# Four low-rank products side by side, a decay product in two column groups, and half of the context statistics on another engine

**Profiler page.** The page is one execution under the profiler, slowest core; times in us unless marked ns, Lnnn a source line. Parts: engine busy times, 40 slices in busy tenths (PEclk is TensorE's granted clock), DMA queues, the critical chain, the costliest instruction groups (busy, mean ns, idle before and its releaser), DMA issues.

```text
span 275.8 us, 4010 instructions; the slowest of 8 cores (270.1 to 275.8 us)
## 1 busy us (share of the span) xinstructions
PE 253.0 (92%) x1466; PEld 172.7 (63%) x1466; DVE 199.2 (72%) x349; ACT 111.6 (40%) x194; POOL 144.4 (52%) x101
## 2 busy tenths in 40 slices
PE   0789999995999999999999999998788999999995
PEld 0644646872644577677578888886565566565754
DVE  0797999899979989988572648137879767769054
ACT  1533043596262442311362263105333556547360
POOL 1002646027669799999595000050006978689750
PEclk9999999999579999999999999999999999999999
DMA  6999965999784294500760492896024800000001
GB/s 168 272 351 324 295 169 171 198 288 269 205 226 110 80 271 111 154 0 0 242 217 0 130 241 53 193 203 183 0 48 109 190 3 2 1 2 1 2 4 76
DMA packets 17380, 38.35 MB, mean 139 GB/s; under 512 B 2782, under 2 KB 4735, under 8 KB 16976
## 3 DMA queue, kind: packets, MB, share of 16 engines
q1 hardware_dynamic: 16768, 36.51, 47.9%
q10 hardware_dynamic: 592, 1.59, 2.1%
HBM read 29.87 MB, written 1.06 MB: 112 GB/s over the span
## 4 chain that ended last, share of the span: by engine, by line
PE 74%; DMA 11%; DVE 8%; ACT 2%; SPq 2%; issue 2%; POOL 1%; ACTq 0%; DVEq 0%
PE bank L1207 9%; PE bank L1568 7%; DMA w_Wv<-in_Wv 6%; PE bank L1325 6%; PE bank L1611 5%; PE bank L1326 5%; PE bank L1327 5%; PE bank L1591 5%; PE bank L1218 5%; PE bank L1338 3%; PE bank L1252 3%; PE bank L1411 3%; PE bank L1636 3%; PE bank L1400 3%; DMA v_rows<-v_sb 2%; PE bank L1598 2%
## 5 line engine op out<-in xcount | busy, mean ns | idle before, releaser
L1152 DVE TENSOR_REDUCE mx<-bank 128x1 f32<-128x512 f32 x64 | 41.8, 686 | 10.5 <-PE bank L1568 9.2
L1014 DVE TENSOR_TENSOR_SCAN st<-bank,kv 128x256 f32<-128x256 f32 x64 | 40.4, 673 | 4.8 <-POOL rs L632 4.8
L632 POOL TENSOR_TENSOR rs<-st,r_sb 128x514 f32<-128x514 f32 x32 | 37.8, 1187 | 11.5 <-issue 4.8
L888 ACT ACTIVATE pt<-bank 128x1024 f32<-128x1024 f32 x32 | 31.4, 1024 | 24.6 <-PE bank L1591 23.7
L663 POOL TENSOR_TENSOR acc<-acc,pt 128x1024 f32<-128x1024 f32 x15 | 36.0, 2397 | 3.2 <-ACT pt L888 2.3
L1568 PE MATMUL bank<-k_rows,q_rows 97*128 97x512 f32 x64 | 26.5, 446 | 5.5 <-DVE mx L1152 2.9
L1004 DVE TENSOR_TENSOR kv<-vb,bank 128x512 f32<-128x512 f32 x32 | 21.8, 682 | 2.2
L1568 PEld LDWEIGHTS bank<-k_rows,q_rows 97*128 97x128 f32 x64 | 11.4, 187 | 16.4 <-issue 9.9
L571 POOL TENSOR_TENSOR mix_value<-mix_value,xn 128x512 f32<-128x512 f32 x4 | 6.2, 1558 | 26.1 <-DVE mix_value L941 26.1
L1591 PE MATMUL bank<-q_rows,k_rows 98*128 98x256 f32 x128 | 18.8, 288 | 0.7 <-ACT pt L888 0.4
L1591 PEld LDWEIGHTS bank<-q_rows,k_rows 98*128 98x128 f32 x128 | 17.3, 189 | 2.6 <-ACT pt L888 1.0
(11 more groups left out here) (203 smaller groups left out, 546.2 us busy)
## 6 DMA issues: line engine op xcount, KB each, us to landing
vb<-v_rows SPq DMA_DIRECT2D x16, 512.0 KB, 6.8
k_rows<-k_part SPq DMA_DIRECT2D x48, 128.0 KB
w_Wv<-in_Wv SPq DMA_DIRECT2D x2, 1024.0 KB, 13.4
ctok<-in_ctok SPq DMA_DIRECT2D x2, 1024.0 KB, 12.9
w_Wk<-in_Wk SPq DMA_DIRECT2D x2, 1024.0 KB, 13.7
c<-in_cT SPq DMA_DIRECT2D x2, 1024.0 KB, 18.6
w_Wo<-in_Wo SPq DMA_DIRECT2D x2, 1024.0 KB, 5.9
w_Wr<-in_Wr SPq DMA_DIRECT2D x1, 1024.0 KB, 17.4
```

The lines of the kernel that those rows point to most:

```text
L632: pool.tensor_tensor(rs[:, u % NRS], st[:, u % 2], r_sb[:, u // NPAIR, :].unsqueeze(1).to_broadcast([P, PAIR, OWN]), ALU.mult).then_inc(rs ...
L888: act.activation(pt[step % NPT][:].rearrange("p (e j) q -> p e (j q)", e=2), bank[:, e:e + 2, :], ACT.Exp, scale=SCALE).then_inc(exp_done, 1)
L1014: ins = dve.tensor_tensor_scan(st[:, u % 2, i, 1:OWN], bank[:, WPS + m // 2, m % 2 * KV:(m % 2 + 1) * KV], kv[:, u % 2, i, :], 0.0, ALU.mu ...
L1152: dve.reduce_max(mx[:, g % 2, i % HALF, n:n + 1], bank[:, tile % 2, :], AX.X).then_inc(scores_read, 1)
```

**Old kernel.**

| what | us |
|---|---|
| median of three runs | 278.76 (276.89 to 280.54) |
| the profiled execution's own time | 277.6 |
| its span, slowest core (core 5) | 275.8 |
| spans of the eight cores | 270.1 to 275.8 |
| TensorE, VectorE, ScalarE, GpSimd busy | 253.0, 199.2, 111.6, 144.4 |
| TensorE's mean granted clock, core 5 | 0.981 |

**Reference program.**

```python
xn = _ln(x, ln1_w, ln1_b)
sx = _token_shift(xn, state[:, i1])
xxx = jnp.tanh((xn + sx * maa_x) @ maa_w1).reshape(b, l, 5, 1, EXTRA_MAA)
xxx = jnp.matmul(xxx, maa_w2).reshape(b, l, 5, E)
x5 = xn[:, :, None] + sx[:, :, None] * (maa_stack + xxx)
w = jnp.exp(-jnp.exp(time_decay + jnp.tanh(x5[:, :, 1] @ decay_w1) @ decay_w2))
r = (x5[:, :, 3] @ Wr.T).reshape(b, l, H, S)
k = (x5[:, :, 0] @ Wk.T).reshape(b, l, H, S)
v = (x5[:, :, 2] @ Wv.T).reshape(b, l, H, S)
g = jax.nn.silu(x5[:, :, 4] @ Wg.T)
def step(s, rkvw):
    r_t, k_t, v_t, w_t = rkvw
    a = k_t[:, :, :, None] * v_t[:, :, None, :]
    out = jnp.einsum('bhk,bhkd->bhd', r_t, u * a + s)
    return (a + w_t[:, :, :, None] * s, out)
...
x = x + att * g @ Wo.T          # then a feed-forward part on _ln(x)
...
a = _layer_norm(audio_kv, ln_gamma, ln_beta)      # the context
# K, V from a; Q from x; softmax(Q K^T * scale) V; @ Wo.T; gated residual
```

**Modification.** The four low-rank products of a tile (decay, value, key, receptance) are made one behind the other into the banks 0 to 3, and VectorE makes all four mixes of a tile before it goes to the next; the value and key additions are GpSimd's, each behind the receptance of its tile. The inner decay product is made a tile at a time between the value products, as two halves of 255 columns on two groups of output rows, with two columns left over, in the free columns of the banks 4 and 5. The statistics of the second half of the context move from VectorE to ScalarE (two passes of four activations), and its affine step from behind the receptance to behind the tasks. Six instead of four context tiles are scaled ahead of the masks. `Wv2` is loaded ahead of `Wg`. The tasks, and what goes behind them, stand in another order.

```diff
-FIRST_MIXES, NEXT_MIXES = [DECAY, VALUE], [KEY, RECEPT]
+MIXES = [DECAY, VALUE, KEY, RECEPT]
+HELD = L // 2 - LEAD
+DEC_PARTS = [(slice(0, HELD), 0, 0), (slice(HELD, 2 * HELD), 0, DEC), (slice(2 * HELD, L), 1, 0)]
+N_EARLY = 6
...
-TASKS = [("bonus", 0), ("decay", 0), ("values", 0), ("decay", 1), ("later", 0), ("total", 0), ("bonus", 1),
-         ("later", 1), ("bonus", 2), ("bonus", 3), ("values", 1), ("keys", 0), ("keys", 1), ("gate", 0), ("gate", 1),
-         ("gate", 2), ("state", 0), ("gate", 3), ("rows", 0), ("rows", 1), ("rows", 2), ("rows", 3), ("rows", 4),
+TASKS = [("decay", 0), ("decay", 1), ("values", 0), ("bonus", 0), ("bonus", 1), ("bonus", 2), ("later", 0),
+         ("total", 0), ("later", 1), ("values", 1), ("bonus", 3), ("keys", 0), ("keys", 1), ("gate", 0), ("gate", 1),
+         ("state", 0), ("gate", 2), ("gate", 3), ("rows", 0), ("rows", 1), ("rows", 2), ("rows", 3), ("rows", 4),
...
-BEHIND = {("values", 0): [("value weight", 0), ("value weight", 1)],
-          ("decay", 1): [("value weight", 2), ("value weight", 3)], ("total", 0): [("context", 4)],
-          ("later", 1): [("context", 5), ("context", 6)], ("values", 1): [("context", 7)],
...
+BEHIND = {("decay", 1): [("value weight", 0), ("value weight", 1)],
+          ("values", 0): [("value weight", 2), ("value weight", 3)], ("bonus", 1): [("context", 0)],
+          ("later", 1): [("context", 1), ("context", 2)],
+          ("values", 1): [("context", 3), ("context", 4), ("context", 5)],
...
+        load_weight("Wv2")
         load_weight("Wg")
-        load_weight("Wv2")
...
-            pool.wait_ge(first_read, 2 * t + 2)
-            pool.tensor_tensor(mix[VALUE][:, t, :], mix[VALUE][:, t, :], xn[:, t, 1:L + 1], ALU.add).then_inc(mixed[VALUE], 1)
-        for t in range(ET):
-            pool.wait_ge(next_read, 2 * t + 1)
-            pool.tensor_tensor(mix[KEY][:, t, :], mix[KEY][:, t, :], xn[:, t, 1:L + 1], ALU.add).then_inc(mixed[KEY], 1)
+            pool.wait_ge(mixed[RECEPT], t + 1)
+            for m in (VALUE, KEY):
+                pool.tensor_tensor(mix[m][:, t, :], mix[m][:, t, :], xn[:, t, 1:L + 1], ALU.add).then_inc(mixed[m], 1)
...
+        act.wait_ge(c_loaded[1], 16)
+        for n in range(XT):
+            if n >= 1:
+                act.wait_ge(c_summed, n)
+            act.activation(c_work[:, 0, :], ctok[:, XT + n, :], ACT.Copy, scale=1.0 / E,
+                           accum_out=c_stats[:, XT + n, 0:1]).then_inc(c_summed, 1)
+        act.wait_ge(c_summed, XT)
+        act.activation(c_back[:], c_stats[:, XT:KT, 0], ACT.Copy, scale=-E ** -0.5).then_inc(c_centred, 1)
+        act.wait_ge(c_centred, 1)
         act.preload_act_table_set(LOG_EXP)
-        act.wait_ge(measured, XT + KT)
+        for n in range(XT):
+            if n >= 1:
+                act.wait_ge(c_centred, n + 1)
+            act.activation(c_work[:, 1, :], ctok[:, XT + n, :], ACT.Square, scale=E ** -0.5, bias=c_back[:, n:n + 1],
+                           accum_out=c_stats[:, XT + n, 1:2]).then_inc(c_centred, 1)
+        act.wait_ge(c_centred, 1 + XT)
+        act.wait_ge(measured, XT + XT)
...
         for t in range(ET):
-            dve.wait_ge(first_filled, t + 1)
-            mix_of(DECAY, t, t % 2 * 2, first_read)
-            mix_of(VALUE, t, t % 2 * 2 + 1, first_read)
-            dve.wait_ge(first_read, 2 * t + 1)
+            dve.wait_ge(low_filled, t + 1)
+            for n, m in enumerate(MIXES):
+                mix_of(m, t, n, low_read)
+            dve.wait_ge(low_read, 4 * t + 4)
             add_normed(DECAY, t)
-            if t >= 2:
-                for i in (2 * t, 2 * t + 1):
-                    count_context(i)
-                    measure_context(i - 1)
-        measure_context(KT - 1)
-
-        for t in range(ET):
-            dve.wait_ge(next_filled, t + 1)
-            mix_of(KEY, t, t % 2 * 2, next_read)
-            mix_of(RECEPT, t, t % 2 * 2 + 1, next_read)
-            dve.wait_ge(next_read, 2 * t + 2)
             add_normed(RECEPT, t)
...
-        for i in range(ET):
+        for i in range(N_EARLY):
             scale_context(i)
...
+        def low_rank_four(t):
+
+            if t >= 1:
+                pe.wait_ge(low_read, 4 * t)
+            for n, m in enumerate(MIXES):
+                ins = low_rank(m, t, n)
+            ins.then_inc(low_filled, 1)
...
+        def decay_inner(t):
+
+            pe.wait_ge(mixed[DECAY], t + 1)
+            for cols, b, row in DEC_PARTS:
+                ins = pe.matmul(bank[row:row + DEC, DEC_IN + b, OWN:OWN + cols.stop - cols.start], w_dec1[:, t, :],
+                                mix[DECAY][:, t, cols], start=False, stop=(t == ET - 1), skip_group_check=True)
+            if t == ET - 1:
+                ins.then_inc(decin_filled, 1)
...
-        low_rank_first(0)
-        low_rank_first(1)
-        keep_multiplying(3)
-        low_rank_first(2)
+        low_rank_four(0)
+        keep_multiplying(6)
+        low_rank_four(1)
         pe.wait_ge(*weight_loaded("Wv"))
         pe.wait_ge(hidden_ready, 2)
+        pe.wait_ge(dec_loaded, 32)
         own_values(0)
-        low_rank_first(3)
+        decay_inner(0)
+        low_rank_four(2)
+        decay_inner(1)
         own_values(1)
-        low_rank_next(0)
+        low_rank_four(3)
+        decay_inner(2)
         own_values(2)
-        low_rank_next(1)
+        low_rank_gate()
+        decay_inner(3)
         own_values(3)
-        low_rank_next(2)
-        low_rank_next(3)
...
-        for m in (1, 2, 3, 0):
-            pe.wait_ge(*((v_read, m + 1) if m else (dec_ready, 1)))
+        for m in (2, 3, 1, 0):
+            pe.wait_ge(v_read, m + 1)
+            if m < 2:
+                pe.wait_ge(dec_ready, len(DEC_PARTS))
```

More of the change, by code:

```diff
@@ L146 @@
         _used += _time
[L150 to L155, removed]
-CARRIED_BEHIND = {10: 2, 13: 3}
-BEHIND = {("values", 0): [("value weight", 0), ("value weight", 1)],
-          ("decay", 1): [("value weight", 2), ("value weight", 3)], ("total", 0): [("context", 4)],
-          ("later", 1): [("context", 5), ("context", 6)], ("values", 1): [("context", 7)],
[L163 to L166, removed]
+LOW_AT = {("context", 0): 11, ("context", 1): 13, ("context", 2): 14, ("context", 3): 15, ("context", 4): 17,
+          ("context", 5): 18, ("context", 6): 20, ("context", 7): 22, ("value weight", 0): 3, ("value weight", 1): 7,
+          ("value weight", 2): 9, ("value weight", 3): 12, ("key weight", 0): 25, ("key weight", 1): 27,
+          ("key weight", 2): 28, ("key weight", 3): 28, ("receptance", 0): 22}
+KEYS_READ_AT, STATE_READ_AT = (13, 14), 16
+BONUS_OUT_AT = (8, 9, 9, 14)
+CARRIED_BEHIND = {10: 2, 13: 3}
+BEHIND = {("decay", 1): [("value weight", 0), ("value weight", 1)],
+          ("values", 0): [("value weight", 2), ("value weight", 3)], ("bonus", 1): [("context", 0)],
+          ("later", 1): [("context", 1), ("context", 2)],
+          ("values", 1): [("context", 3), ("context", 4), ("context", 5)],
+          ("keys", 0): [("context", 6), ("context high", 0)],
+          ("keys", 1): [("context", 7), ("context high", 1), ("context high", 2), ("context high", 3)],
+          ("gate", 0): [("context high", 4), ("context high", 5)],
+          ("gate", 1): [("context high", 6), ("context high", 7)], ("rows", 0): [("key weight", 0)],
           ("rows", 2): [("key weight", 1), ("key weight", 2), ("key weight", 3)]}
@@ L192 @@
 N_KEYS = G * HALF
-K_FILL = [2, 6, 8, 12, 16, 24]
+K_FILL = [2, 5, 8, 14, 16, 24]
 N_LAID = 2
@@ L272, in layer @@
     c_bc = at("c_bc", pA, [P, S2, 2])
+    c_back = at("c_back", pX + 112, [P, XT])
+    c_work = at("c_work", places["vb"], [P, 2, E])
     lora = at("lora", pA + 2048, [P, ET, L])
@@ L352, in layer @@
     hidden_filled, hidden_ready = sem("hidden_filled"), sem("hidden_ready")
-    first_filled, first_read, next_filled, next_read = (sem(n) for n in ("first_filled", "first_read", "next_filled", "next_read"))
+    low_filled, low_read = sem("low_filled"), sem("low_read")
+    c_summed, c_centred = sem("c_summed"), sem("c_centred")
     lr_gate_filled, gate_mix_read = sem("lr_gate_filled"), sem("gate_mix_read")
@@ L495, in _ @@
         load(x2[:], a["xT"], x_own_loaded)
-        sp.wait_ge(lr_gate_filled, 2)
+        sp.wait_ge(lr_gate_filled, 1)
         load(mask8[:], a["mask"], x_own_loaded)
@@ L702, in _ @@
         act.preload_act_table(ACT.Tanh)
+        act.wait_ge(c_rows_moved, 16)
+        act.dma_start(c_bc[:], c_rows.unsqueeze(0).to_broadcast([P, S2, 2])).then_inc(c_rows_moved, 16)
         for m in range(ET):
@@ L710, in weight_high @@
             act.activation(W_high[n][:, t, :], W[n][:, t, :], ACT.Copy).then_inc(w_high_made, 1)
-        act.wait_ge(c_rows_moved, 16)
-        act.dma_start(c_bc[:], c_rows.unsqueeze(0).to_broadcast([P, S2, 2])).then_inc(c_rows_moved, 16)
         act.wait_ge(decin_filled, 1)
-        act.activation(dec[0:DEC, :], bank[0:DEC, DEC_IN, :], ACT.Tanh).then_inc(dec_ready, 1)
```

(69 more changed lines are left out.)

**After the run.** The edit saved 1.2% of the run time.

The changed kernel took 277.29 us (median of 12 runs) beside 279.09 us for the kernel before (12 runs). The ratio over the runs that are compared is 0.9879, with a 95% interval of 0.9832 to 0.9926: about 3.4 us faster. In some runs of most kernels two or more cores show a mean TensorE clock of 0.90 or less and spans of 291 us or more, and the ratios leave out these and every run more than 1.5% above the fastest of its kernel (five of the changed kernel, at 277.6 to 279.7 us), so that the ratio is not that of the medians. With only the run at 309.93 us left out the medians are 276.9 and 279.1 us, 2.1 us apart, so the gain is 2 to 3.4 us by how one counts. The profiled execution has a span of 272.6 us on its slowest core (275.8 before).

The account below looks back on a forecast made before the run. The front counts only by when the recurrence starts, with VectorE and GpSimd nearly full from there; VectorE's 2 us are lost to the later values. Start -0.5, later tasks -0.5 to +1 give 278.2 us, range 274.0 to 282.5.

Parts of the forecast that it names:

- the sum behind them: Whole kernel: start of the recurrence -0.5 us, later tasks -0.5 to +1 us.
- the two steps that missed: Store of the values takes 7.9 us, putting first `kv` at about 60; TensorE's stop until `Wv2`, at 67 to 69, stays.
- VectorE's branch: Front, before the first `kv`: two scalings made earlier, statistics' broadcast still near 46 us, VectorE ready at about 58, some 2 us sooner.
- The later values: Front, GpSimd and value products: last value mix behind all key and receptance mixes, values finished at about 44.5 us instead of 38.
- the step that failed: Behind the values: store of 7.9 us to 52.5, then broadcast of 6.7 to 7.7, first `kv` at about 60.
- The stop behind the first values: Recurrence: TensorE stops until `Wv2` has landed, expected at 67 to 69 us, and the low clock behind it stays.

**Why the prediction was right in its time and wrong in two of its steps.**

**The outcome and its cause.** The changed kernel takes 0.9879 of the time before (0.9832 to 0.9926). Two small parts of the change carry this. One is that six instead of four context tiles are scaled ahead of the masks: the first `kv`, VectorE's first product of the recurrence, comes at 56.0 to 57.5 us over the cores instead of 59.1 to 60.8, and with the number put back to four alone it was at 59.3 to 61.8 us and the cores' spans were 272.6 to 275.3 us instead of 269.8 to 272.6. The other is the new order of tasks and loads, of which one piece is shown to be needed, that `Wv2` is loaded ahead of `Wg`: with that alone undone the kernel took 1.0229 (1.0144 to 1.0314) of the time before, since TensorE stood waiting for up to 8.0 us and its clock fell to 0.50 to 0.69. Both together suffice: the kernel before with only the new order and the six early scalings took 0.9842 (0.9781 to 0.9903). So the four products side by side, the decay product in two column groups and ScalarE's statistics earned nothing that these runs can measure. The slowest core shows the steps, in one profiled execution each: 275.8 us before, 274.8 us with the order alone, 273.3 us with the order and the six scalings, 272.6 us with the whole change. Not tested are the swap of the two loads with the tasks as before, and the six scalings with the old order; how the gain divides between task order and loads is open.

**The time.** 278.2 us was forecast, the same within 2%, with a range of 274.0 to 282.5; 277.29 us came. The range and the 2% hold, but the sum behind them was about zero, and 2 to 3.4 us were gained. That the number lies so near is in part luck: the two steps that missed both erred to the slow side, by 2 us or more each, and the forecast still landed within 1 us of the median.

**VectorE's branch: right, a little short.** The prediction had VectorE ready at about 58 us, by two scalings moved ahead of the masks; the first `kv` is at 56.0 to 57.5 us. The mask of `e`, VectorE's short step in the midst of the scalings, comes near 54 us in either kernel, at the end of TensorE's key and decay products; behind it stand 6.5 us of work before and 2.9 us after. The prediction also had the broadcast of the statistics land near 46 us as before, in spite of ScalarE's statistics. Those did bring nothing, but the broadcast came earlier for another reason: it landed at 42.8 to 45.7 us instead of 45.8 to 48.4, and at 43.5 to 46.1 us with the statistics back on VectorE in the changed front. From issue to landing it took 4.5 to 5.9 us instead of 6.4 to 7.5, as the store of the values no longer ran beside it. Taken alone in the kernel before, ScalarE's statistics left the first `kv` at 59.2 to 60.8 us and cost 1.07% (0.37% to 1.78%); the trace suggests, without a run to isolate it, that this is because the store was slow on seven cores there, as explained next, instead of on three.

**The later values: right in the term, wrong in what hangs on it.** The values were expected at 44.5 us instead of 38, and ScalarE copies them from 43.5 to 45.2 us. The sum for this does not add up as written (four tiles of 3.7 us from 24.64 us end at 39.4, not 41); VectorE ended at 41.4 us all the same, because it waited 2.98 us ahead of the third tile, which the sum didn't have. What hangs on the values is the step that failed. The store was taken at 7.9 us from the trace of before, which put the first `kv` at about 60 us and let it eat VectorE's gain. From the first issue of the store to the first issue of the values' broadcast it took 4.2 us (45.21 to 49.42 us), the store's last part alone 2.84 us instead of 6.50, and no `kv` waited at the start.

The 7.9 us belonged to the slowest core and to what ran beside the store there. On three cores of the kernel before, the broadcast of the statistics was issued before the store's last part, and the store took 7.9 to 8.9 us to the next issue; on the five others the broadcast was issued behind it, and the store took 4.4 to 5.5 us. Over the 32 cores of the four kernels with the old front (the kernel before, and it with only the statistics moved, only the new order, or the order and six scalings) it is 7.1 to 9.2 us on the 13 with the broadcast ahead of the last part, 4.2 to 6.2 us on the 16 with it at least 0.3 us behind, and 7.1 to 8.3 us on the three in between. In the changed kernel the broadcast is issued ahead of ScalarE's value copies instead of behind them, the values come later, and it has landed before the store begins. The Trainium skill, "DMA: Bandwidth & Descriptors", section "Issuing engines are not separate DMA queues", says that DMAs started by different engines run on the same 16 DMA engines and interleave. The trace agrees: issued by ScalarE and SyncE, each of the two transfers took longer beside the other.

**The stop behind the first values: wrong.** It was expected to stay, with `Wv2` at 67 to 69 us and the low clock behind it. `Wv2`'s split begins at 63.2 to 65.8 us, TensorE's waits there are 0.5 to 1.0 us each, where the late cores had 3.3 to 4.9 us, and the clock between 69 and 80 us is 1.00 on all eight cores (0.53 to 0.85 on four of them before). Two things were missed: with the store shorter the load is issued only 2.0 us later (51.98 instead of 49.97 us), and as the first of the two weights it takes 13.8 instead of 17.0 us. The late cores of before are the three whose store was slow: there `Wv2` was issued at 50.0 to 50.9 us, on the others at 46.1 to 47.9. The stop may not be gone for good: in five of the changed kernel's twelve runs one or two cores take 275.8 to 277.8 us at a mean clock of 0.975 to 0.988, and no trace of such a run was kept.

**Where part of the gain stayed.** On cores with the full clock the recurrence took 68.4 us from the first `kv` to the last scan; after the change it takes 70.2 to 72.4. The new order alone makes it 70.9 to 71.0 us on every core. In the changed kernel the last scan starts 64.1 to 64.4 us behind the first split of `Wv2` on all eight cores, while its distance from the first `kv` varies by 2.2 us. This reading says that the weight, and no longer the start, sets the end there. It comes from the trace alone: no kernel with a still earlier `Wv2` was run. It would explain why the front's earlier start bought no more than order and six scalings without it.

**What to carry to other kernels.**

Ask of each wait which work on the waiting engine could be done ahead of it: with the order of tasks and loads, moving two scalings across a mask was worth as much as the whole change with its rebuilt front. A duration of a transfer read from a trace holds for the company it had there; before it goes into a sum, look at what ran beside it, whether the other cores show the same duration, and whether the change parts the two. With the slowest of eight cores as the metric, look for what only some cores suffer: here a slow store on three of them, behind it a weight that came 1.4 to 3.5 us later, and the lower clock behind the wait.

**What the runs showed of the hardware that was not expected.**

- The last part of the store of the values landed 6.5 to 7.5 us after its issue on the three cores of the kernel before where the broadcast of the statistics had been issued ahead of it, 3.0 to 4.1 us on the five where the broadcast came behind it, and 2.3 to 2.9 us in the changed kernel without that company.
- After a wait of TensorE the clock isn't decided by the wait alone: in the kernel before, five cores waited 1.53 us at the same place; four kept a granted clock of 1.00 from 69 to 80 us, and one (core 6) fell to 0.57. The three cores that waited 3.3 to 4.9 us had 0.53 to 0.85.
- VectorE's addition of two inputs in SBUF, 128x257, took 0.42 us in the changed kernel (core 4) and 1.02 to 1.20 us in the kernel before (core 5), where GpSimd's addition ran at the same time; scalings that otherwise take 0.69 us took up to 1.22 us beside GpSimd's gate additions. The Trainium skill, "SBUF — State Buffer", section "Who interferes with whom", says that a VectorE instruction with two SBUF inputs contends with a GpSimd instruction that reads SBUF; these rows agree.
